# Layer 1 of a four-layer kernel: eight pair units become units of one batch, with high and low tokens stacked

**Profiler page.** One profiled execution on the slowest core, in us unless ns is written; L12 is line 12 of the kernel. 1 busy time (PEld: TensorE's weight loads), 2 busy tenths in 40 slices (PEclk: granted clock), 3 DMA queues, 4 the chain that ended last, 5 costly groups with the idle time before them and its releaser, 6 DMA issues. The chain is left out here.

```text
span 1228.7 us, 26999 instructions
## 1 busy us (share of the span) xinstructions
PE 1193.5 (97%) x8060; PEld 1052.7 (86%) x8060; DVE 912.4 (74%) x1360; ACT 726.4 (59%) x1234; POOL 482.8 (39%) x753
## 2 busy tenths in 40 slices
PE   7889999999999999999999999999998999999897
PEld 7778888888888888888888888899998999999797
DVE  7956676767767676776667677677776899999577
ACT  4345555555555555555555555566666776767486
POOL 5541132223213233432333333142323576777475
PEclk9899999999999999999999999999998999999899
DMA  4133444444444444544444444466783555553023
GB/s 145 68 129 103 162 165 140 142 166 169 160 162 168 140 142 163 170 160 162 169 142 143 158 166 162 147 218 209 216 228 115 175 176 169 182 176 123 15 54 78
DMA packets 57139, 185.48 MB, mean 151 GB/s; under 512 B 6368, under 2 KB 29152, under 8 KB 57056
## 3 DMA queue, kind: packets, MB, share of 16 engines
q1 hardware_dynamic: 57056, 184.45, 45.1%
HBM read 177.09 MB, written 7.34 MB: 150 GB/s over the span
## 5 line engine op out<-in xcount | busy, mean ns | idle before, releaser
L738 PE MATMUL bank<-xg,whl 128*128 128x256 f32 (+1 forms) x736 | 221.3, 301 | 0.0
L740 PE MATMUL bank<-xg,whl 128*128 128x256 f32 (+1 forms) x736 | 221.0, 300 | 0.0
L739 PE MATMUL bank<-xg,whl 128*128 128x256 f32 (+1 forms) x736 | 220.9, 300 | 0.0
L738 PE MATMUL bank<-ahl,whl 128*128 128x256 f32 (+1 forms) x608 | 210.1, 346 | 9.4 <-DVE ahl L521 5.9
L960 POOL TENSOR_TENSOR acc<-acc,y 128x128 f32 x168 | 105.4, 627 | 273.7 <-DVE y L1268 202.5
L740 PE MATMUL bank<-ahl,whl 128*128 128x256 f32 (+1 forms) x608 | 202.4, 333 | 0.0
L739 PE MATMUL bank<-ahl,whl 128*128 128x256 f32 (+1 forms) x608 | 201.8, 332 | 0.0
L1140 ACT ACTIVATE ahl<-bank 128x512 fp32r<-128x512 f32 x136 | 81.5, 599 | 157.0 <-DVE bank L1221 157.0
L1221 DVE TENSOR_TENSOR bank<-bank,gel 128x512 f32<-128x512 f32 x136 | 95.1, 699 | 77.1 <-ACT gel L1134 39.8
L739 PEld LDWEIGHTS bank<-xg,whl 128*128 128x128 f32 x736 | 138.7, 188 | 5.8
L740 PEld LDWEIGHTS bank<-xg,whl 128*128 128x128 f32 x736 | 138.7, 188 | 5.8
(11 more groups left out here) (192 smaller groups left out, 2769.5 us busy)
## 6 DMA issues: line engine op xcount, KB each, us to landing
raw<-in_w SPq DMA_DIRECT2D x208, 768.0 KB, 4.5
acc<-in_x SPq DMA_DIRECT2D x8, 512.0 KB, 3.7
parts<-w_parts SPq DMA_DIRECT2D x16, 256.0 KB, 5.9
out<-acc SPq DMA_DIRECT2D x32, 128.0 KB, 2.4
stage<-in_weight SPq DMA_DIRECT2D x16, 128.0 KB, 3.9
stage<-in_mask SPq DMA_DIRECT2D x16, 128.0 KB, 4.0
w_parts<-stage SPq DMA_DIRECT2D x32, 64.0 KB, 3.6
w_parts<-last SPq DMA_DIRECT2D x16, 64.0 KB, 4.0
```

Of the source, the lines that this page charges most:

```text
L738: mm(out, w_lo, x_hi, start=start, stop=False, **kw)
L739: mm(out, w_hi, x_lo, start=False, stop=False, **kw)
L740: return mm(out, w_hi, x_hi, start=False, stop=stop, **kw)
```

**Old kernel.**

- median of 3 runs: 1228.23 us (1227.18 to 1229.42)
- the profiled execution: 1230.51 us, span 1228.7 us
- TensorE matmul busy: 1193.5 us (97%)
- VectorE busy: 912.4 us (74%)
- ScalarE busy: 726.4 us (59%)
- GpSimd busy: 482.8 us (39%)
- granted TensorE clock, mean: 0.988 of full speed

**Computes.**

```python
def _gemma_mlp(x, gate_w, up_w, down_w):
    g = jnp.einsum('bsh,hi->bsi', x, gate_w)
    u = jnp.einsum('bsh,hi->bsi', x, up_w)
    return jnp.einsum('bsi,ih->bsh', jax.nn.gelu(g, approximate=True) * u, down_w)
...
rw = jax.nn.softmax(router_logits.astype(jnp.float32), axis=-1)
w, sel = jax.lax.top_k(rw, TOP_K)
w = w / w.sum(axis=-1, keepdims=True)
...
dense_w = jnp.zeros((B, E), x.dtype).at[jnp.arange(B)[:, None], sel].add(w)
# scan over the experts: acc + we[:, None, None] * _gemma_mlp(x, g, u, d)
out = out + _gemma_mlp(x, shared_gate, shared_up, shared_down)
...
x = x + _L0_cond_ref(x, cond_8, ...)
x = x + _L1_cond_ref(x, cond_8, ...)
x = x + _L2_cond_ref(x, cond_8, ...)
x = x + _L3_cond_ref(x, cond_8, ...)
```

**Patch.** The routing has groups of eight, four, two and one. The 16 units become eight of two batches and eight of one; the 136 routed slots become 128, none empty. In a unit of one batch the stationary operand holds the batch's high tokens in its first 64 columns and the low ones in the other 64. Two passes (weights low, weights high) then give both halves on separate partitions. ScalarE copies the upper half to SBUF, VectorE adds it to the lower, and gelu and product work on 64 partitions. The transpose stands one place later in TensorE's order, after the down projection of the block's previous half. The activation is stacked in the same way ahead of the down projection, and the way back is a matmul with two stacked identities, which adds the halves. The output weighing of the wide block stays where it was.

```diff
-N_PAIR = (2 * NB + NE * (PAIR - 1)) // PAIR - (N_EIGHT * EIGHT + N_FOUR * BLK) // PAIR
+N_PAIR = (2 * NB - NE * (PAIR - 1)) // PAIR - (N_EIGHT * EIGHT + N_FOUR * BLK) // PAIR
+N_ONE = 2 * NB - N_EIGHT * EIGHT - N_FOUR * BLK - N_PAIR * PAIR
+N_UNIT = N_PAIR + N_ONE
...
+            pool.tensor_tensor(mem["fold"][:, :], ident[:, 0:TOK], ident[:, TOK:], ALU.add)
...
-ROUTED = 32
-N_ROUTE = ROUTED + 16
-N_TABLE = 24
+ROUTED = 33
+N_ROUTE = ROUTED + 21
+N_TABLE = 25
...
+def split2(mm, out, x, w_hi, w_lo, start, stop):
+
+    mm(out, x, w_lo, start=start, stop=False)
+    return mm(out, x, w_hi, start=False, stop=stop)
...
+            if is_one(j, one):
+                batch = pool.value_load(bslot[0:1, ds(SLOT2 + slots_before(j, one), 1)], min_val=0, max_val=NB - 1)
+                for h in range(2):
+                    m = pool.tensor_copy(xone[:, u, :, h, :],
+                                         xhl[:, ds(batch, 1), h * KD:(h + 1) * KD, :]
+                                         .rearrange("p b k t -> p (b k) t"))
+                m.then_inc(s_xr, 1)
+                return
...
+                if is_one(j, one):
+                    m = split2(mm, out, xr[:, u, k, :], w[0], w[1], start=k == 0, stop=k == KD - 1)
...
+                if is_one(j, one):
+                    m = mm(ps_or[:, BT + k * TOK:BT + (k + 1) * TOK], yr[:, k * P:(k + 1) * P], fold[:, :],
+                           start=True, stop=True)
...
+                if is_one(j, one):
+                    m = split2(mm, ps_or[:, 0:D], ahlr[:, 0, c * P:(c + 1) * P],
+                               whlr[:, 0, o:o + D], whlr[:, 1, o:o + D], start=start, stop=stop)
...
                 project(b, s, 0, u, shared)
-                if behind:
-                    pair_turn(js[0] * n_st + js[1])
+                if behind and not is_one(js[0], one):
+                    pair_turn(*js)
...
                     down(b - 1, n_st - 1, 1)
+                if behind and is_one(js[0], one):
+                    pair_turn(*js)
                 project(b, s, 1, u, shared)
...
+        def one_upper(q):
+
+            n = q - N_PAIR * n_st
             se.wait_ge(s_rgu, q + 1)
+            wait(se, s_rsum, n)
+            se.activation(halves[TOK:, :], ps_r[TOK:, :], ACT.Copy).then_inc(s_rup, 1)
...
+                se.activation(gelr[0:TOK, :], halves[0:TOK, 0:STEPH], ACT.Gelu_apprx_tanh).then_inc(s_rgel, 1)
...
-                if behind:
-                    pair_gelu(q - 1)
+                was_one = is_one(j if s else j - 1, one)
+                if behind and was_one:
+                    one_upper(q - 1)
+                elif behind:
+                    pair_gelu(q - 1, False)
                 if paired:
                     pair_w_hi(j, s)
+                if behind and was_one:
+                    pair_gelu(q - 1, True)
                 gelu(t)
...
+        def one_sum(q):
+
+            dve.wait_ge(s_rup, q - N_PAIR * n_st + 1)
+            dve.wait_ge(s_ract, q)
+            nc.vector.tensor_tensor(halves[0:TOK, :], ps_r[0:TOK, :], halves[TOK:, :], ALU.add)\
+                .then_inc(s_rsum, 1)
...
+                nc.vector.tensor_tensor(actr[0:TOK, :], halves[0:TOK, STEPH:], gelr[0:TOK, :],
+                                        ALU.mult).then_inc(s_ract, 1)
...
-                if behind:
-                    pair_act(q - 1)
+                was_one = is_one(j if s else j - 1, one)
+                if behind and was_one:
+                    one_sum(q - 1)
+                elif behind:
+                    pair_act(q - 1, False)
                 if paired:
                     pair_w_lo(j, s)
+                if behind and was_one:
+                    pair_act(q - 1, True)
                 act(t)
```

More of the change, by code:

```diff
@@ L38 @@
 N_FOUR = (2 * NB - NE * (BLK - 1)) // BLK - N_EIGHT * (EIGHT // BLK)
-N_PAIR = (2 * NB + NE * (PAIR - 1)) // PAIR - (N_EIGHT * EIGHT + N_FOUR * BLK) // PAIR
-ROUTED1 = N_EIGHT * EIGHT + N_FOUR * BLK + N_PAIR * PAIR
+N_PAIR = (2 * NB - NE * (PAIR - 1)) // PAIR - (N_EIGHT * EIGHT + N_FOUR * BLK) // PAIR
+N_ONE = 2 * NB - N_EIGHT * EIGHT - N_FOUR * BLK - N_PAIR * PAIR
+N_UNIT = N_PAIR + N_ONE
+ROUTED1 = 2 * NB
 SLOT4 = NB + N_EIGHT * EIGHT
 SLOT2 = SLOT4 + N_FOUR * BLK
+SLOT1 = SLOT2 + N_PAIR * PAIR
 SLOTS1 = NB + ROUTED1
 N_WIDE = N_SHARED + N_EIGHT
-N_EBLK1 = N_WIDE + N_FOUR + N_PAIR
-LEVELS = 3
+N_EBLK1 = N_WIDE + N_FOUR + N_UNIT
+SIZES = (EIGHT, BLK, PAIR, 1)
+LEVELS = len(SIZES)
 N_TOP1 = (NB + NE * (BLK - 1)) // BLK
 SLOTS2 = N_TOP1 * BLK
-assert N_WIDE == N_PAIR + 1 and N_WIDE % 2 == 1 and N_FOUR % 2 == 0 and N_TOP1 % 2 == 0
+assert N_PAIR == N_ONE == N_SHARED and N_WIDE == N_UNIT + 1 and N_WIDE % 2 == 1 and N_FOUR % 2 == 0 and N_TOP1 % 2 == 0
 assert I1 == 4 * STEPH and H2 == 2 * STEPH
@@ L170, in build @@
                     y2=sb("y2", [P, KD * PT]),
-                    wtok=sb("wtok", [P, N_PAIR]),
+                    wtok=sb("wtok", [P, N_UNIT]),
                     ident=sb("ident", [P, P]),
+                    fold=sb("fold", [P, TOK]),
                     stage=stage,
@@ L294, in layer0 @@
     starts2 = rb(1, N_TOP1)
-    ended = rb(1, n_routed * LEVELS * NE)
-    n_ended = rb(1, n_routed)
+    most = max(n_routed - N_UNIT, N_UNIT, N_TOP1)
+    ended = rb(1, most * LEVELS * NE)
+    n_ended = rb(1, most)
     yrep = rb(P, NB)
@@ L361, in _ @@
             n_fill = 6
-            four, pair = N_EIGHT, N_EIGHT + N_FOUR
+            four, pair, one = N_EIGHT, N_EIGHT + N_FOUR, N_EIGHT + N_FOUR + N_PAIR
             iotas = ((iota_e, [[1, NE]], 0, 0), (iota_b, [[0, P]], 0, 1), (iota_s, [[1, ROUTED1]], 0, 0),
@@ L365, in _ @@
                      (starts1[:, four:pair], [[BLK, N_FOUR]], SLOT4 - NB, 0),
-                     (starts1[:, pair:], [[PAIR, N_PAIR]], SLOT2 - NB, 0),
+                     (starts1[:, pair:one], [[PAIR, N_PAIR]], SLOT2 - NB, 0),
+                     (starts1[:, one:], [[1, N_ONE]], SLOT1 - NB, 0),
                      (mem["bslot1"][:, 0:NB], [[1, NB]], 0, 0),
@@ L422, in _ @@
             step(pool.tensor_tensor(first, end, run[:, 0], ALU.subtract))
-            moved = first[:NB, 0, NE:].rearrange("p (a e) -> p a e", a=2)
-            before = first[:NB, 0, 0:2 * NE].rearrange("p (a e) -> p a e", a=2)
-            sizes = run[:NB, 0, 0, 0:2 * NE].rearrange("p (a e) -> p a e", a=2)
+            moved = first[:NB, 0, NE:].rearrange("p (a e) -> p a e", a=LEVELS - 1)
+            before = first[:NB, 0, 0:(LEVELS - 1) * NE].rearrange("p (a e) -> p a e", a=LEVELS - 1)
+            sizes = run[:NB, 0, 0, 0:(LEVELS - 1) * NE].rearrange("p (a e) -> p a e", a=LEVELS - 1)
             step(pool.tensor_tensor(shift, moved, before, ALU.subtract))
@@ L431, in _ @@
                 step(pool.tensor_tensor(pos[:, a, :], rank[:, a, :], first[:NB, a, 0:NE], ALU.add))
-            for lv in range(2):
+            for lv in range(LEVELS - 1):
                 step(pool.tensor_tensor(pos[:, 0, :], pos[:, 0, :], shift[:, lv, :], ALU.add))
@@ L533, in counts @@
                 dve.wait_ge(s_sel, 1)
-                for row, n, over in ((0, 16, 0), (1, 16, 0), (2, 16, PAIR - 1), (3, 24, BLK - 1)):
-                    step(nc.vector.tensor_scalar(icnt[:, row, :], b7[:, n:n + NE], float(over), None, ALU.add))
-                for row, size in ((0, EIGHT), (1, BLK), (2, PAIR), (3, BLK)):
+                for row in range(LEVELS):
+                    step(nc.vector.tensor_copy(icnt[:, row, :], b7[:, 16:16 + NE]))
+                step(nc.vector.tensor_scalar(icnt[:, LEVELS, :], b7[:, 24:24 + NE], float(BLK - 1), None, ALU.add))
+                for row, size in enumerate(SIZES + (BLK,)):
+                    if size == 1:
+                        continue
                     step(nc.vector.tensor_scalar(icnt[:, row, :], icnt[:, row, :], size.bit_length() - 1,
@@ L561, in experts @@
             def experts():
-                for a, n, n_e, starts in ((0, n_routed, LEVELS * NE, starts1), (1, N_TOP1, NE, starts2)):
+                units = n_routed - N_UNIT
+                dst1 = mem["eblk1"][:, N_SHARED:]
+                for a, n, n_e, starts, dst in (
+                        (0, units, LEVELS * NE, starts1[:, 0:units], dst1[:, 0:units]),
+                        (0, N_UNIT, LEVELS * NE, starts1[:, units:], dst1[:, units:]),
+                        (1, N_TOP1, NE, starts2, mem["eblk2"][:, :])):
                     over = ended[:, 0:n * n_e].rearrange("p (n e) -> p n e", e=n_e)
@@ L581, in slots @@
                     rows = slice(j * TOK, (j + 1) * TOK)
-                    pairs = b7[rows, SLOT2 - NB:ROUTED1].rearrange("p (n j) -> p n j", j=PAIR)
-                    step(nc.vector.tensor_copy(mem["wtok"][rows, :], pairs[:, :, j]))
+                    pairs = b7[rows, SLOT2 - NB:SLOT1 - NB].rearrange("p (n j) -> p n j", j=PAIR)
+                    step(nc.vector.tensor_copy(mem["wtok"][rows, 0:N_PAIR], pairs[:, :, j]))
+                step(nc.vector.tensor_copy(mem["wtok"][:, N_PAIR:], b7[:, SLOT1 - NB:ROUTED1]))
```

(180 more changed lines are left out.)

38 lines of the change are left out of this document (21 added, 17 removed).

**After the run.** The kernel now needs 1.7% less time.

| | before | after |
|---|---|---|
| median | 1228.45 us (1227.18 to 1229.42, 4 runs) | 1208.40 us (1207.17 to 1208.88, 4 runs) |
| span of the profiled execution | 1228.7 us | 1207.0 us |

The ratio is 0.9834, 95% interval 0.9821 to 0.9847: 20 us faster. The forecast was 1211.0 us, between 1205.5 and 1216.5.

The account below looks back on a forecast made before the run. TensorE was taken to bound the stage where the change acts, busy 100.00 of 100.00 us. Gain 22.4 - 2.4 - 1.2 - 1.5 = 17.3 us, so 1211.0 us was predicted, range 1205.5 to 1216.5.

Parts of the forecast that it names:

- TensorE's dropped passes: In the eight one-batch units, each step loses one of three passes: 0.70 us a step, 22.4 us over 32 steps.
- The other engines fit: Added ScalarE copy (0.60 us) and VectorE addition (0.70 us) a step; VectorE rises from 69% to some 80%, still fitting.
- The later transpose: In the one-batch units' steps, moving the activation's transpose later gives the longer chain about 1.4 us, just enough.
- way to a slower kernel: The chain misses its slot in all 32 steps by 1 us or more: 32 us lost, about 1240 us; slower 0.03.
- The end of the stage: At the wide stage's end nothing covers the longer chain before the last transpose: 1.2 us of waiting.
- the wait for the output weighing: In each block's first step TensorE may wait while VectorE weighs outputs: 0.3 us for 8 blocks, 2.4 us.
- the routing: Extra small routing operations on VectorE in layer 0 cost 1.5 us.

**Why the prediction was right in its time and its main cause, and wrong in three small terms.**

**The main cause: TensorE's dropped passes.** In a unit of one batch the batch's high and low tokens lie side by side in the stationary operand, so two matmul passes do the work of three. The wide stage is bound by TensorE, and each of the 32 steps of the eight one-batch units has four matmuls fewer. The forecast was 0.70 us a step, from spacings of 0.23 us (512 columns) and 0.12 us (256). The plain steps went from 10.66 to 10.70 us down to 9.96 to 10.01, 0.69 us less in the mean. With the third pass issued again in these eight units, and all else of the change kept, the kernel took 1230.24 us against 1208.40; with the low-token pass left out of eight units of the kernel before, and nothing else of the change made, 1208.95 against 1228.38.

The Trainium skill, TensorE: Matmul & The Clock Gate, "Wait — 56ns, not 53.3ns?", gives 215.7 ns from start to start for 512 columns at 2.4 GHz; an estimate from its rule, with 109 ns for 256 columns, would be 0.65 us a step. The trace shows 0.23 us with a weight load of 0.19 us for each matmul, at a granted clock of 1.00, the upper of the two levels, and the measured 0.69 us a step decides.

**The other engines fit, as forecast.** VectorE was put at 80% of the time and came to 78.85 us in 100. The added copy (ScalarE) and addition (VectorE) on 64 partitions took 0.59 and 0.69 us, as long as their 128-partition likes (0.60 and 0.70): halving the partitions saved nothing. The Trainium skill, VectorE: DVE Perf Modes, "Why `tensor_reduce` can't reduce along partition axis", says that each of the 128 partition lanes is a pipeline of its own, and the trace agrees for the addition.

**The later transpose is needed, and just enough, as forecast.** The unit's activation now goes through copy, addition, gelu and product, and so its transpose on TensorE was moved behind six matmuls that were already there. The product ends 0.4 us ahead of it in the first step of a block (613.85 and 614.28 us). With the transpose put back in its early place the kernel took 1235.88 us, TensorE waiting for the product in all 32 steps: a step cost 0.93 us more, against the gain of 0.69. The forecast's way to a slower kernel was that the longer chain misses its slot by 1 us or more in every step; that was the right size for a kernel without the move.

**The end of the stage cost what was forecast.** No further step covers the last transpose there. It came 1.1 us late; the forecast was 1.2.

**Wrong: the wait for the output weighing.** The forecast took 0.3 us in the first step of each of eight blocks, 2.4 us, because VectorE also weighs the wide block's outputs there. The trace shows next to none: the weighing is done 0.2 us ahead of the matmul that needs its bank, and TensorE reached that matmul 3.51 us after the transpose, against 3.48 us where nothing is weighed.

**Left out: the way back.** The unit's weighted output is turned back by TensorE, before the change with two plain transposes beside the other one, now with a matmul with two stacked identities, which also adds the halves, in a place apart. The forecast charged nothing for this. The seven steps of the stage that hold it take 0.47 us more than the plain ones (10.43 to 10.48 us), before the change 0.23 (10.89 to 10.91): 0.24 x 8 = 1.9 us. With plain transposes beside the other one, and the adding left out, the kernel took 1206.15 us, 2.25 us less. The cost is the kind of matmul and not its place: to the next matmul it takes 0.36 us, apart or beside the other transpose, and plain transposes 0.13 to 0.14 us, apart or beside. This loss has nearly the size of the wait that wasn't there, so by luck the two errors nearly cancelled.

**Wrong: the routing.** The forecast took 1.5 us for extra small operations on VectorE in layer 0. No loss that goes with the new routing can be seen: the first gelu of a unit starts at 116.1 us in the changed kernel and at 115.2 to 115.9 in three other kernels with the new routing, against 115.5 in the kernel before and 115.9 in the other kernel with the old one.

**The sum as the runs have it.** From the plain steps the passes are worth 0.69 x 32 = 22.1 us, and 22.1 - 1.9 - 1.1 = 19.1 us, against 20.05 between the medians and 18.8 to 22.0 by the interval. From one transpose ahead of the eight units to the last one of the stage, 363.4 us passed before the change, 344.3 after it and 341.5 with the passes alone left out. So the stage gained 19.1 us there too: 21.9 from the passes, less 2.8 for the way back and the end. The profiled executions differ by more, 21.7 us. Most of the rest lies in layer 2, as the last section shows, and whether it has to do with the change stays open.

**What to carry to other kernels.**

Where one engine is busy all the time, a change is worth the instructions it takes from that engine at their start-to-start spacing, as long as the longer chain on the other engines ends before the place where that engine asks for it. So look for that place first: here one move of a transpose, over six matmuls that were already there, decided between 20 us gained and 7.5 us lost. Small new matmuls on the busy engine, such as the way back with its 1.9 us, belong in the sum too.

**What the runs showed of the hardware that was not expected.**

The way-back matmul is short but not cheap. It has 64 columns, half of the transposes it replaces, and is plain fp32: its two matmuls a block are recorded as four, each with a weight load. In the changed kernel 0.36 us pass from its start to that of the next matmul (622.93 to 623.29); two transposes of 128 columns, right behind two others, took 0.14 us before (590.47 to 590.61), and 0.13 us where they stood by themselves (461.56 to 461.69, in the changed kernel).

Layer 2, whose code the change doesn't touch, took different times in the profiled executions between the same two waits of TensorE for VectorE (954.06 to 1141.46 us before, 935.45 to 1119.47 after). The windows view over that stretch, its sums alone, before and after:

```profile
sum 187.40, PE 185.62 PEld 181.78 DVE 172.86 ACT 132.99 POOL 127.73; mean PE 46.41 PEld 45.45 DVE 43.21 ACT 33.25 POOL 31.93
```

```profile
sum 184.02, PE 182.94 PEld 181.41 DVE 173.84 ACT 133.68 POOL 127.09; mean PE 45.74 PEld 45.35 DVE 43.46 ACT 33.42 POOL 31.77
```

VectorE is busy 92 to 94% of it, with nearly the same work. The kernel before with the passes left out took 187.45 us there; the changed kernel with the third pass back took 184.40, with the transpose in its early place 186.91, and with the plain way back 185.21. This is where the profiled spans differ by more than the wide stage explains; the two kernels with the old routing have the two longest times, but with one profile each, whether that is chance or has a cause stays open.
